# Where y and the screening buffers stand, which x1 stay on the chip, and who rounds the weights

## The chip, the core and the metric

The kernel runs on one core of one Trainium2 chip. The metric is device time in microseconds, from one launch. PE is the matmul engine (PEld its weight loads), DVE, ACT and POOL are the vector, scalar and GpSimd engines, SP is the engine that issues most transfers.

## The reference, cut to what matters

```
x  = x + attn(cond(x))            # x: 32 x 64 x 1024, weights of cond chosen by itok
h2 = x @ W.T + b + coeff[b] * (x @ (2*mask[b] - 1))    # mask: 32 x 1024 x 1024 int32
q  = clip(round(h2 / s), -127, 127),  s = max|h2| / 127   # over the whole of h2
x  = x + bf16(q @ w_int.T) * bf16(s * w_scale) + bias
```

`attn` finds the six largest autocorrelations of each row and adds the shifted rows, weighted by their softmax. The kernel screens for the usual case, in which lag 0 outweighs every other lag and the sum is the row itself: y = cond(x), and x1 = x + y.

## The kernel before

**Pairs and steps.** The 32 batches are handled as 16 pairs of 64 rows each (`PAIRS`, `LAST` = 15). A pair has 16 steps (`STEPS`), one per chunk t = 16p + s of the mask: 128 rows of 1024 int32, half a MB. SP loads two chunks at a time (`load_mask`, 128 loads of 1 MB) into a ring of ten slots (`R`). A slot is loaded again when PE has used it (`sign_used`). ACT or DVE turns the integers in place into +1 and -1 (`convert`, L641 on ACT, L929 on DVE; `by_dve` says which), `LEAD` = 2 steps before PE multiplies them (`difference`, L440). Beside it PE runs x1 times W in three passes per half (`linear`, L467 to L469; 16 halves per pair, `HALVES`, eleven of them in the pair's own steps 5 to 15 and five in the next pair's first steps).

**Each engine's list.** Every engine's instructions stand in an order written out by hand, step by step, and each engine takes them strictly in that order. The lists below name pair p and step s. ACT also issues the loads of x (`load_x`) and the stores of x1 (`store_odd`, `store_even`, `store_late`).

**The screening of the next pair** runs one pair ahead: y on PE (`cond_y`, L375) and ACT (`evac_y`, L603, at s = 15), `folds` on DVE, small matmuls on PE (`fold_transposed` at s = 2, `spectrum`, `odd_correlation`, `count_clear`), `make_x1` on DVE at s = 8 (L906; it counts up `x1_sb`), then `transpose_x1` on PE, the rounded part xs on ACT (`xt_high`, L624) and the rest on DVE (`xt_low`, L916).

**h2.** After eight chunks ACT copies the other batch's part out of PSUM, scaled, into h2 of the pair (`scaled_other_part`, L649), DVE adds the own part (`both_parts`, L936), then x1 times W (`add_linear`). PE turns h2 (`transpose_h2`, L420), DVE puts it back with the second bias (`evac_h2`, L948) and takes its largest value (`abs_max`, L953). All 16 turned pairs stay in `h2t`, one slot of 4 KB per partition each. A late pair's slot is free until that pair's step 9, so the early x1 (`x_late`), `warm`, `row` and `ones_row` lie in late slots.

**Where x1 waits for the last stage.** Three of the 16 pairs keep x1 in `x_keep` (`ON_CHIP`), the last one in `x_odd`. The other twelve are stored to DRAM during the mask stage and read back after it (`STORED`): six odd ones, 6 and 8, and 0, 1, 2, 4 from late slots at the places in `LATE_AT`. The slot that ACT writes next is waited for in `scaled_other_part` (`late_stored`), and POOL waits to clear half of the last slot (L1143).

**W.** Eight parts k of W are loaded in pair 0 (`load_w`). Each is rounded into `w_hi`, by POOL for k = 0 to 3 (L1141) and by ACT for k = 4 to 7 (`weights_high`, L658, at p = 0, s = 9, 12, 15 and p = 1, s = 0), and DVE makes the rest `w_lo` (`weights_low`, L971). `linear` of pair 0 waits for both.

**The last pair.** The second batch's second half is multiplied after all chunks (`last_difference`, L450). Half of the last h2 is turned before that (L555, at s = 13) after `add_last_linear` on DVE (L966), the rest comes through L564. The integer weights are loaded into `w_words` (L341, L344), over `y` and `bias_row`, and widened by DVE (three) and ACT (five) (`integer_weights`, L976 and L654).

**The last stage** starts when the largest value of all h2 is known (L1056 to L1072; PE runs 20 matmuls meanwhile, L366): per pair ACT rounds (L768), DVE clips (L1100, L1103), PE multiplies (L594), ACT and DVE scale and add x1 (L774, L1110, L1115), SP stores.

Of the kernel before, what the change touches and what calls it, by code (L numbers as in the profile page):

```python
# [16 lines left out]
P = 128  # L17
# [19 lines left out]
EVEN_STORED = (6, 8)  # L37
LATE_STORED = (0, 1, 2, 4)
LATE_AT = {(10, 0): 3, (12, 0): 2, (14, 0): 1, (14, 8): 0}
ON_CHIP = (10, 12, 14)  # L40
# [24 lines left out]
SIGNS_AHEAD = 4  # L65

# [59 lines left out]
def adaln_attn_ffn(nc, x_in, itok, mask, cond_w, w2t, wqt, consts, tables, t_eye, out):  # L126
# [5 lines left out]
    with ExitStack() as ctx:  # L132
# [12 lines left out]
        def sem(name):  # L145
# [12 lines left out]
        y = sb("y", [P, L], F32)  # L158
# [13 lines left out]
        odd = sb("odd", [P, HALF], F32)  # L172
        fold = sb("fold", [P, QT], BF16)
        folded_t = sb("folded_t", [P, 2, P], BF16)
        power_t = sb("power_t", [P, 2, P], BF16)
# [12 lines left out]
        bit_u = over("odd", "bit_u", [P, 10, 8], U32)  # L188
        bit, bit_not = (over("odd", name, [P, 10, 8], F32, at) for name, at in (("bit", 320), ("bit_not", 640)))
# [4 lines left out]
        magic = sb("magic", [P, 1], F32)  # L194
        amax, amax_all, zero, rest, quot, xsc, inv_scale, both32 = (
            over("odd", name, [P, 1], F32, 32 * i) for i, name in enumerate(
                ["amax", "amax_all", "zero", "rest", "quot", "xsc", "inv_scale", "both32"]))
        both = over("odd", "both", [P, 1], BF16, 32 * 8)


        x_late = [over("h2t", f"x_late{i}", [P, L], F32, (LAST - i) * 4 * L) for i in range(len(LATE_STORED))]
# [3 lines left out]
        w_words = [over("y", "w_words0", [P, KC // 2, L // 4], I32), over("bias_row", "w_words1", [P, KC // 2, L // 4], I32)]  # L205
# [84 lines left out]
        def high_done(k):  # L290
            return (w_hi_pool, k + 1) if k < KC // 2 else (w_hi_act, k + 1 - KC // 2)
# [71 lines left out]
        def _(pe):  # L363
# [59 lines left out]
            def difference(p, s):  # L423
# [19 lines left out]
                if t == CHUNKS - 1:  # L443
                    last_difference()

# [80 lines left out]
            for p in range(PAIRS):  # L526
                o, n, m = p - 1, p + 1, p + 2
                for s in range(STEPS):
# [21 lines left out]
                    if s == 13 and p == LAST:  # L550
                        pe.wait_ge(before_last_sb, 2)
                        pe.wait_ge(ht_sb, 2 * LAST)
                        for half in range(2):
                            for c in range(4):
                                mm = pe.transpose(quarters(half)[:, c, :], h2t[:, LAST, 4 * half + c, :], eye[:])  # L555
                            mm.then_inc(ht_mm, 1)
# [12 lines left out]
            pe.wait_ge(wq_dve, 3)  # L569
            pe.wait_ge(wq_act, 5)  # L570
# [28 lines left out]
        def _(act):  # L599
# [44 lines left out]
            def scaled_other_part(b):  # L644
                act.wait_ge(sign_used, KC * b + KC)
                r, other_rows = rows_of(b % 2), rows_of(1 - b % 2)
                if LAST - b // 2 < len(LATE_STORED):
                    act.wait_ge(late_stored[LAST - b // 2], 16)
# [57 lines left out]
            for p in range(PAIRS):  # L706
                o, n, m = p - 1, p + 1, p + 2
                for s in range(STEPS):
                    if s == 0 and p == 1:
                        weights_high(7)  # L710
# [24 lines left out]
                    if p == 0 and s in (9, 12, 15):  # L735
                        weights_high({9: 4, 12: 5, 15: 6}[s])
                    if p > 0 or s + LEAD >= SIGNS_AHEAD:
                        convert(STEPS * p + s + LEAD)
                    if s == 0 and p == LAST:
                        side_by_side(p, 0)  # L740
                        scaled_other_part(2 * p - 1)
# [4 lines left out]
                    if p == LAST and s in (12, 13, 14):  # L746
                        act.wait_ge(last_lin, 2)
                        integer_weights(s - 9)
# [3 lines left out]
            integer_weights(6)  # L752
# [36 lines left out]
        def _(dve):  # L789
# [183 lines left out]

            def integer_weights(k):
# [9 lines left out]
            make_x1(0)  # L984
            xt_low(0)
            convert(3)
            folds(1)
            dve.wait_ge(const_sb, 1)
            dve.wait_ge(table_in, 16)
            dve.wait_ge(eye_in, 16)  # L990
            nc.vector.tensor_tensor(both_rows[:], eye[:, 0:C], eye[:, C:P], ALU.add).then_inc(rows_sb, 1)
            dve.wait_ge(rows_sb, 1)
            nc.vector.tensor_scalar(both_rows[:], both_rows[:], const[:, B - 1:B], None, ALU.mult).then_inc(rows_sb, 1)

            for p in range(PAIRS):
                o, n, m = p - 1, p + 1, p + 2
                for s in range(STEPS):
# [4 lines left out]
                    if p == 1 and s == 0:  # L1002
                        weights_low(7)
# [178 lines left out]
```

## Time and profile before

| what | value |
|---|---|
| median of 3 runs | 466.0 us (462.3 to 466.19) |
| profiled execution, its own time | 465.07 us |
| its span, first to last instruction | 463.3 us |
| mean granted clock of PE | 0.987 of full speed |
| busy share of the span: PE, DVE, ACT, POOL | 97%, 68%, 67%, 2% |
| read from DRAM, written to it | 155.03 MB, 14.68 MB |

The profiled execution's time is 1.8 us above its span, the launch's two ends. Times in the rows are microseconds from the span's start. A busy PE is not PE at its peak, since matmuls are pipelined and their ends modelled. The share of DMA is the mean over the core's 16 DMA engines.

### The profile page before, as it was taken

What the parts mean: (1) busy time and instruction counts of PE and PEld (TensorE: products, weight loads), DVE (VectorE), ACT (ScalarE), POOL (GpSimd) and SP (SyncE); (2) the same over time, 40 slices, a digit from 0 to 9 for tenths busy, and PEclk for the clock granted to TensorE, in tenths of its full rate; (3) what the DMA queues carried; (4) which work ended last, traced back from release to release, by engine and by line L of the source; (5) the groups of instructions that cost most, each with busy time, mean ns of one, the idle gap of its engine ahead of it and who ended that gap; (6) DMA issues with size and microseconds to landing.
All of it is one profiled execution on the core that took longest, in us unless ns stands there. A gap on an engine that the chain in (4) does not pass through costs nothing.

```text
span 463.3 us, 5918 instructions
## 1 busy us (share of the span) xinstructions
PE 447.5 (97%) x2073; PEld 319.6 (69%) x2080; DVE 313.6 (68%) x473; ACT 311.2 (67%) x386; POOL 7.1 (2%) x15
## 2 busy tenths in 40 slices
PE   7987899999999999999999999999999999999996
PEld 2565687878787777777777777877787887644443
DVE  1575875757575858575767666767666575788886
ACT  2667677776767676767676776777676657565662
POOL 0210000000000000000000000000000000000000
PEclk9889899999999999999999999999999999999999
DMA  7999999999999999999999999999999996953434
GB/s 283 419 415 417 370 396 376 395 377 418 380 419 404 419 389 421 415 418 393 422 400 419 376 418 397 419 392 415 391 421 392 380 397 271 381 241 137 177 140 183
DMA packets 31117, 170.20 MB, mean 367 GB/s; under 512 B 5731, under 2 KB 6115, under 8 KB 14692
## 3 DMA queue, kind: packets, MB, share of 16 engines
q1 hardware_dynamic: 26674, 154.66, 83.0%
q10 hardware_dynamic: 4402, 15.07, 8.4%
q8 instruction: 17, 0.28, 0.3%
q14 instruction: 24, 0.20, 0.1%
HBM read 155.03 MB, written 14.68 MB: 366 GB/s over the span
## 4 chain that ended last, share of the span: by engine, by line
PE 79%; DMA 13%; DVE 4%; issue 2%; ACT 2%; ACTq 1%; DVEq 0%
PE dif L440 21%; DMA ring_i<-in_mask 12%; PE lin L467 10%; PE lin L468 10%; PE lin L469 10%; PE dif L594 5%; PE ab L375 5%; PE lin L594 3%; PE ab L420 3%; PE ab L413 2%; PE ab L594 2%; PE dif L366 2%; PE ab L389 1%; PE dif L578 1%; DVE w_lo L971 1%
## 5 line engine op out<-in xcount | busy, mean ns | idle before, releaser
L641 ACT ACTIVATE ring<-ring_i 128x1024 fp32r<-128x1024 int32 x161 | 163.9, 1052 | 61.4 <-DMA ring_i<-in_mask 60.6
L440 PE MATMUL dif<-ring,xs 128*128 128x512 f32 x504 | 172.2, 423 | 3.9 <-DVE ring L929 2.0
L440 PEld LDWEIGHTS dif<-ring,xs 128*128 128x128 f32 x504 | 88.2, 191 | 30.4 <-ACT ring L641 7.2
L467 PE MATMUL lin<-w_hi,xw 128*128 128x512 f32 x240 | 95.0, 396 | 2.9 <-DVE w_lo L971 2.9
L468 PE MATMUL lin<-w_lo,xw 128*128 128x512 f32 x240 | 94.8, 395 | 0.0
L469 PE MATMUL lin<-w_hi,xs 128*128 128x512 f32 x240 | 94.3, 393 | 0.0
L929 DVE TENSOR_SCALAR ring<-ring_i 128x1024 fp32r<-128x1024 int32 x95 | 65.6, 696 | 18.3 <-DMA ring_i<-in_mask 17.8
L467 PEld LDWEIGHTS lin<-w_hi,xw 128*128 128x128 f32 x240 | 45.5, 190 | 13.8 <-ACT w_hi L658 2.5
L469 PEld LDWEIGHTS lin<-w_hi,xs 128*128 128x128 f32 x240 | 45.4, 189 | 10.3
L468 PEld LDWEIGHTS lin<-w_lo,xw 128*128 128x128 f32 x240 | 45.5, 189 | 10.2
L936 DVE SCALAR_TENSOR_TENSOR h2t<-dif,const,h2t 64x1024 f32<-64x1024 f32 x31 | 39.7, 1280 | 5.2 <-ACT h2t L649 4.8
L649 ACT ACTIVATE h2t<-dif,const 64x1024 f32<-64x1024 f32 x31 | 34.5, 1112 | 0.8
L635 ACT ACTIVATE xw<-xs 128x512 fp32r<-128x512 f32 x32 | 19.9, 623 | 21.0 <-PE lin L469 21.0
L805 DVE TENSOR_REDUCE other<-ab 128x1 f32<-128x256 f32 x16 | 6.8, 425 | 36.3 <-PE ab L396 36.3
L948 DVE TENSOR_TENSOR h2t<-ab,table 128x512 f32<-128x512 f32 x32 | 21.9, 687 | 7.7 <-PE ab L420 3.9
L943 DVE TENSOR_TENSOR h2t<-lin,h2t 128x512 f32<-128x512 f32 x30 | 20.6, 690 | 5.3 <-PE lin L469 4.7
L624 ACT ACTIVATE xs<-ab 128x512 fp32r<-128x512 f32 x32 | 17.4, 595 | 9.5 <-PE ab L413 9.2
L603 ACT ACTIVATE y<-ab 128x1024 f32<-128x1024 f32 x14 | 14.3, 1024 | 12.6 <-PE ab L375 12.6
L916 DVE TENSOR_TENSOR xs<-ab,xs 128x512 fp32r<-128x512 f32 x32 | 20.5, 681 | 2.9 <-ACT xs L624 2.9
L798 DVE TENSOR_TENSOR odd<-y 128x512 f32<-128x512 f32 x15 | 10.4, 692 | 17.8 <-ACT y L603 17.8
L420 PE MATMUL ab<-eye,h2t 128*128 128x128 f32 x120 | 18.7, 278 | 0.0
L768 ACT ACTIVATE rnd<-h2t,magic,inv_scale 128x1024 f32<-128x1024 f32 x15 | 18.4, 1232 | 0.0
(150 smaller groups left out, 475.7 us busy)
## 6 DMA issues: line engine op xcount, KB each, us to landing
ring_i<-in_mask SPq DMA_DIRECT2D x128, 1024.0 KB, 9.9
back<-x_scratch SPq DMA_DIRECT2D x12, 512.0 KB, 9.4
out<-back SPq DMA_DIRECT2D x12, 512.0 KB, 2.6
w_raw<-in_w2t SPq DMA_DIRECT2D x8, 512.0 KB, 11.2
x_odd<-in_x ACTq DMA_DIRECT2D x7, 512.0 KB, 7.6
x_scratch<-x_odd ACTq DMA_DIRECT2D x6, 512.0 KB, 7.4
x_keep<-in_x ACTq DMA_DIRECT2D x5, 512.0 KB, 8.0
x_late<-in_x ACTq DMA_DIRECT2D x4, 512.0 KB, 7.4
```

Of the source, the lines that this page charges most:

```text
L375: mm = pe.matmul(dst[:, i, :], cond[m % 2][:], x_of(m)[:, i * HALF:(i + 1) * HALF], start=True, stop=True)
L420: mm = pe.transpose(quarters(bank)[:, c, :], h2t[:, o, k, :], eye[:])
L440: mm = pe.matmul(dif[par][:, i, :], lhs, ring[:, t % R, i * HALF:(i + 1) * HALF], start=(c == 0), stop=(c == KC - 1))
L467: pe.matmul(lin[:, i, :], xw[:, k, :], w_hi[:, k, cols], start=(k == 0), stop=False)
L468: pe.matmul(lin[:, i, :], xw[:, k, :], w_lo[:, k, cols], start=False, stop=False)
L469: mm = pe.matmul(lin[:, i, :], lo, w_hi[:, k, cols], start=False, stop=(k == KC - 1))
L594: mm = pe.matmul(dst[:, i, :], q8[:, b, k, :], w_bf(k)[:, i * HALF:(i + 1) * HALF], start=(k == 0), stop=(k == KC - 1))
L641: nc.scalar.activation(ring[:, t % R, :], ring_i[:, t % R, :], ACT.Copy, scale=2.0, bias=-1.0)\
L649: nc.scalar.activation(h2_of(b // 2)[r, :].rearrange("p (n c) -> p n c", n=2), dif[b % 2][other_rows], ACT.Copy, scale=const[other_rows, b ...
L929: nc.vector.tensor_scalar(ring[:, t % R, :], ring_i[:, t % R, :], 2.0, -1.0, ALU.mult, ALU.add)\
L936: nc.vector.scalar_tensor_tensor(out=part, in0=dif[b % 2][r], scalar=const[r, b:b + 1], in1=part, op0=ALU.mult, op1=ALU.add).then_inc(s_sb, 1)
L948: nc.vector.tensor_tensor(h2t[:, o, ks, :], quarters(bank), bias2[:, ks].unsqueeze(2).broadcast_to([P, 4, P]), ALU.add).then_inc(ht_sb, 1)
```

## The change

- `y` and the screening's `odd`, `fold`, `folded_t`, `power_t` move into the last two slots of `h2t`; the small scalars get a place of their own. Two more `x_keep` fit: pairs 6, 8, 10, 12 and 14 now keep x1 on the chip. Pair 4 is stored from `x_keep` at p = 3, s = 15, and 0, 1, 2 from late slots at (12, 0), (10, 0), (8, 0). There are ten stores and ten loads back in place of twelve.
- `scaled_other_part` of pair 14 waits for the last `make_x1`, that of pair 15 and POOL's clearing wait until DVE has widened four parts of the integer weights, which lie over `y`. DVE widens the first at s = 3 of the last pair; it does four, ACT four.
- POOL rounds two parts of W, ACT six (after the conversions of p = 0, s = 2, 5, 8, 11, 13, and the eighth part at s = 15 ahead of the conversion). DVE makes `w_lo` of the first before `xt_low`, of the others at p = 0, s = 0, 2, 6, 9, 12, 14 and 15; `convert(5)` comes ahead of its list; `both_rows` is made in p = 1.
- The turning of the last h2 stands behind all chunks, ahead of `last_difference`; DVE takes the largest value of that part before it copies `last_dif`.

The diff, blank lines and part of the unchanged lines left out:

```diff
@@ -34,10 +34,11 @@
 ODD_STORED = tuple(range(3, LAST, 2))
-EVEN_STORED = (6, 8)
-LATE_STORED = (0, 1, 2, 4)
-LATE_AT = {(10, 0): 3, (12, 0): 2, (14, 0): 1, (14, 8): 0}
-ON_CHIP = (10, 12, 14)
+EVEN_STORED = (4,)
+LATE_STORED = (0, 1, 2)
+LATE_TOP = LAST - 2
+LATE_AT = {(8, 0): 2, (10, 0): 1, (12, 0): 0}
+ON_CHIP = (6, 8, 10, 12, 14)
@@ -63,6 +64,7 @@
 SIGNS_AHEAD = 4
+POOL_WEIGHTS = 2
@@ -155,7 +157,9 @@
         x_keep = [sb(f"x_keep{i}", [P, L], F32) for i in range(len(ON_CHIP))]
-        y = sb("y", [P, L], F32)
+        y = over("h2t", "y", [P, L], F32, LAST * 4 * L)
+        front = (LAST - 1) * 4 * L
@@ -169,10 +173,10 @@
         ones = sb("ones", [P, 1], BF16)
-        odd = sb("odd", [P, HALF], F32)
-        fold = sb("fold", [P, QT], BF16)
-        folded_t = sb("folded_t", [P, 2, P], BF16)
-        power_t = sb("power_t", [P, 2, P], BF16)
+        odd = over("h2t", "odd", [P, HALF], F32, front)
+        fold = over("h2t", "fold", [P, QT], BF16, front + 2048)
+        folded_t = over("h2t", "folded_t", [P, 2, P], BF16, front + 2560)
+        power_t = over("h2t", "power_t", [P, 2, P], BF16, front + 3072)
@@ -185,24 +189,26 @@
         part_sum = sb("part_sum", [P, 2], F32)
-        bit_u = over("odd", "bit_u", [P, 10, 8], U32)
-        bit, bit_not = (over("odd", name, [P, 10, 8], F32, at) for name, at in (("bit", 320), ("bit_not", 640)))
+        bit_u = over("h2t", "bit_u", [P, 10, 8], U32, front)
+        bit, bit_not = (over("h2t", name, [P, 10, 8], F32, front + at) for name, at in (("bit", 320), ("bit_not", 640)))
         magic = sb("magic", [P, 1], F32)
+        scalars = sb("scalars", [P, 72], F32)
         amax, amax_all, zero, rest, quot, xsc, inv_scale, both32 = (
-            over("odd", name, [P, 1], F32, 32 * i) for i, name in enumerate(
+            over("scalars", name, [P, 1], F32, 32 * i) for i, name in enumerate(
                 ["amax", "amax_all", "zero", "rest", "quot", "xsc", "inv_scale", "both32"]))
-        both = over("odd", "both", [P, 1], BF16, 32 * 8)
-        x_late = [over("h2t", f"x_late{i}", [P, L], F32, (LAST - i) * 4 * L) for i in range(len(LATE_STORED))]
+        both = over("scalars", "both", [P, 1], BF16, 32 * 8)
+        x_late = [over("h2t", f"x_late{i}", [P, L], F32, (LATE_TOP - i) * 4 * L) for i in range(len(LATE_STORED))]
         ones_row = over("h2t", "ones_row", [1, P], F32, 9 * 4 * L)
-        w_words = [over("y", "w_words0", [P, KC // 2, L // 4], I32), over("bias_row", "w_words1", [P, KC // 2, L // 4], I32)]
+        w_words = [over("h2t", "w_words0", [P, KC // 2, L // 4], I32, LAST * 4 * L),
+                   over("bias_row", "w_words1", [P, KC // 2, L // 4], I32)]
@@ -288,7 +294,7 @@
         def high_done(k):
-            return (w_hi_pool, k + 1) if k < KC // 2 else (w_hi_act, k + 1 - KC // 2)
+            return (w_hi_pool, k + 1) if k < POOL_WEIGHTS else (w_hi_act, k + 1 - POOL_WEIGHTS)
@@ -440,9 +446,6 @@
                 mm.then_inc(sign_used, 1)
-                if t == CHUNKS - 1:
-                    last_difference()
@@ -547,13 +550,14 @@
                         cond_y(m)
-                    if s == 13 and p == LAST:
-                        pe.wait_ge(before_last_sb, 2)
-                        pe.wait_ge(ht_sb, 2 * LAST)
-                        for half in range(2):
-                            for c in range(4):
-                                mm = pe.transpose(quarters(half)[:, c, :], h2t[:, LAST, 4 * half + c, :], eye[:])
-                            mm.then_inc(ht_mm, 1)
+            pe.wait_ge(before_last_sb, 2)
+            pe.wait_ge(ht_sb, 2 * LAST)
+            for half in range(2):
+                for c in range(4):
+                    mm = pe.transpose(quarters(half)[:, c, :], h2t[:, LAST, 4 * half + c, :], eye[:])
+                mm.then_inc(ht_mm, 1)
+            last_difference()
@@ -566,8 +570,8 @@
-            pe.wait_ge(wq_dve, 3)
-            pe.wait_ge(wq_act, 5)
+            pe.wait_ge(wq_dve, 4)
+            pe.wait_ge(wq_act, 4)
@@ -644,8 +648,12 @@
                 r, other_rows = rows_of(b % 2), rows_of(1 - b % 2)
-                if LAST - b // 2 < len(LATE_STORED):
-                    act.wait_ge(late_stored[LAST - b // 2], 16)
+                if 0 <= LATE_TOP - b // 2 < len(LATE_STORED):
+                    act.wait_ge(late_stored[LATE_TOP - b // 2], 16)
+                if b == 2 * LAST - 2:
+                    act.wait_ge(x1_sb, PAIRS)
+                if b == 2 * LAST:
+                    act.wait_ge(wq_dve, KC // 2)
@@ -706,8 +714,6 @@
                 for s in range(STEPS):
-                    if s == 0 and p == 1:
-                        weights_high(7)
@@ -732,10 +738,12 @@
                         store_late(LATE_AT[p, s])
-                    if p == 0 and s in (9, 12, 15):
-                        weights_high({9: 4, 12: 5, 15: 6}[s])
+                    if p == 0 and s in (15,):
+                        weights_high(7)
                         convert(STEPS * p + s + LEAD)
+                    if p == 0 and s in (2, 5, 8, 11, 13):
+                        weights_high({2: 2, 5: 3, 8: 4, 11: 5, 13: 6}[s])
@@ -745,11 +753,10 @@
                         act.wait_ge(last_lin, 2)
-                        integer_weights(s - 9)
+                        integer_weights(s - 8)
             nc.scalar.activation(last_dif[:, 0:HALF], dif[1][:, 0, :], ACT.Copy).then_inc(last_dif_act, 1)
-            integer_weights(6)
@@ -971,6 +978,12 @@
+            def rows_of_last():
+                nc.vector.tensor_tensor(both_rows[:], eye[:, 0:C], eye[:, C:P], ALU.add).then_inc(rows_sb, 1)
+                dve.wait_ge(rows_sb, 1)
+                nc.vector.tensor_scalar(both_rows[:], both_rows[:], const[:, B - 1:B], None, ALU.mult)\
+                    .then_inc(rows_sb, 1)
@@ -982,15 +995,14 @@
             make_x1(0)
+            weights_low(0)
             folds(1)
+            convert(5)
             dve.wait_ge(eye_in, 16)
-            nc.vector.tensor_tensor(both_rows[:], eye[:, 0:C], eye[:, C:P], ALU.add).then_inc(rows_sb, 1)
-            dve.wait_ge(rows_sb, 1)
-            nc.vector.tensor_scalar(both_rows[:], both_rows[:], const[:, B - 1:B], None, ALU.mult).then_inc(rows_sb, 1)
@@ -999,11 +1011,13 @@
                         add_bias(1)
-                    if p == 1 and s == 0:
+                    if p == 1 and s == 8:
+                        rows_of_last()
+                    if p == 0 and s == 15:
                         both_parts(2 * p - 1)
-                    if p > 0 or s + LEAD >= SIGNS_AHEAD:
+                    if p > 0 or s + LEAD > SIGNS_AHEAD + 1:
@@ -1011,8 +1025,8 @@
                         both_parts(2 * p - 1)
-                    if p == 0 and s in (0, 1, 3, 5, 10, 13, 15):
-                        weights_low({0: 0, 1: 1, 3: 2, 5: 3, 10: 4, 13: 5, 15: 6}[s])
+                    if p == 0 and s in (0, 2, 6, 9, 12, 14):
+                        weights_low({0: 1, 2: 2, 6: 3, 9: 4, 12: 5, 14: 6}[s])
@@ -1031,17 +1045,17 @@
                         folds(m)
-                    if p == LAST and s in (5, 6, 8):
-                        integer_weights({5: 0, 6: 1, 8: 2}[s])
+                    if p == LAST and s in (3, 5, 6, 8):
+                        integer_weights({3: 0, 5: 1, 6: 2, 8: 3}[s])
                 evac_h2(LAST, half, half)
+            dve.wait_ge(ht_sb, 2 * LAST + 2)
+            abs_max_of(h2t[:, LAST, :, 0:C], LAST)
             nc.vector.tensor_copy(last_dif[:, HALF:L], dif[1][:, 1, :]).then_inc(last_dif_dve, 1)
-            dve.wait_ge(ht_sb, 2 * LAST + 2)
-            abs_max_of(h2t[:, LAST, :, 0:C], LAST)
@@ -1136,10 +1150,10 @@
-            for k in range(KC // 2):
+            for k in range(POOL_WEIGHTS):
                 nc.gpsimd.tensor_copy(w_hi[:, k, :], w_raw[:, k, :]).then_inc(w_hi_pool, 1)
-            pool.wait_ge(late_stored[0], 16)
+            pool.wait_ge(wq_dve, KC // 2)
             pool.wait_ge(amax_row_sb, 1)
```

## Rows read from the trace of the kernel before

**Rows 1.** Windows: us; busy of PE, PEld, DVE, ACT, POOL; clock, DMA share, GB/s.

```profile
45.00:47.00 2.00, 0.12 (x1) 0.00 (x0) 1.14 (x1) 1.98 (x3) 0.00 (x0) 1.00 0.97 406
...
49.00:51.00 2.00, 1.57 (x4) 1.32 (x5) 1.94 (x3) 1.46 (x2) 0.00 (x0) 0.50 0.96 397
...
51.00:74.00 23.00, 23.00 (x109) 17.90 (x108) 16.70 (x25) 14.52 (x19) 0.00 (x0) 0.97 0.94 367
...
97.00:120.00 23.00, 23.00 (x111) 17.72 (x110) 15.51 (x24) 16.54 (x22) 0.00 (x0) 1.00 1.00 395
...
350.00:373.00 23.00, 22.90 (x114) 18.23 (x113) 14.42 (x22) 16.30 (x21) 0.95 (x1) 1.00 0.98 379
```

**Rows 2.** Timeline of ACT: start, duration; one y per pair, at step 15.

```profile
186.26 1.03 ACT L603 ACTIVATE y<-ab 128x1024 f32<-128x1024 f32 x1 [1.08 <-PE ab L375]
209.29 1.03 ACT L603 ACTIVATE y<-ab 128x1024 f32<-128x1024 f32 x1 [0.59 <-PE ab L375]
...
349.83 1.01 ACT L603 ACTIVATE y<-ab 128x1024 f32<-128x1024 f32 x1
```

**Rows 3.** Timeline of PE where pair 0 goes over into pair 1.

```profile
47.24 0.47 PE L467 MATMUL lin<-w_hi,xw 128*128 128x512 f32 x1 [2.12 <-DVE w_lo L971]
...
49.43 0.77 PE L467 MATMUL lin<-w_hi,xw 128*128 128x512 f32 x1 [0.80 <-DVE w_lo L971]
...
52.78 0.71 PE L440 MATMUL dif<-ring,xs 128*128 128x512 f32 x2
```

**Rows 4.** Timeline of ACT there.

```profile
42.91 1.06 ACT L641 ACTIVATE ring<-ring_i 128x1024 fp32r<-128x1024 int32 x1 [2.62 <-DMA ring_i<-in_mask]
...
44.78 1.99 ACT L658 ACTIVATE w_hi<-w_raw 128x1024 fp32r<-128x1024 f32 x2
...
47.93 1.06 ACT L641 ACTIVATE ring<-ring_i 128x1024 fp32r<-128x1024 int32 x1
```

**Rows 5.** Timeline of DVE there.

```profile
45.86 1.23 DVE L971 TENSOR_TENSOR w_lo<-w_raw,w_hi 128x1024 fp32r<-128x1024 f32 x1 [2.25 <-ACT w_hi L658]
...
50.64 0.69 DVE L929 TENSOR_SCALAR ring<-ring_i 128x1024 fp32r<-128x1024 int32 x1
```

**Rows 6.** The loads of W, line L309: from issue to landing; the last one's issue.

```profile
DMA to landing us min/median/max: 5.0/11.2/15.4
...
30.51 0.43 SPq L309 DMA_DIRECT2D w_raw<-in_w2t  x1
```

**Rows 7.** Timeline of pair 14: DVE, ACT and PE.

```profile
364.78 1.22 DVE L906 TENSOR_TENSOR x_odd<-x_odd,y 128x1024 f32<-128x1024 f32 x1 [0.59 <-DVE flag L889]
...
366.18 1.99 ACT L641 ACTIVATE ring<-ring_i 128x1024 fp32r<-128x1024 int32 x2
...
370.09 0.70 PE L440 MATMUL dif<-ring,xs 128*128 128x512 f32 x2
```

**Rows 8.** Timeline of the last pair's end: ACT, then DVE.

```profile
386.76 2.01 ACT L641 ACTIVATE ring<-ring_i 128x1024 fp32r<-128x1024 int32 x2 [0.48 <-DMA ring_i<-in_mask]
388.80 1.11 ACT L649 ACTIVATE h2t<-dif,const 64x1024 f32<-64x1024 f32 x1
...
387.92 0.69 DVE L948 TENSOR_TENSOR h2t<-ab,table 128x512 f32<-128x512 f32 x1 [1.90 <-PE ab L420]
389.94 1.28 DVE L936 SCALAR_TENSOR_TENSOR h2t<-dif,const,h2t 64x1024 f32<-64x1024 f32 x1 [1.34 <-ACT h2t L649]
...
393.56 0.68 DVE L966 TENSOR_TENSOR h2t<-lin,h2t 128x512 f32<-128x512 f32 x1
394.16 0.68 DVE L929 TENSOR_SCALAR ring<-ring_i 128x1024 fp32r<-128x1024 int32 x1
```

**Rows 9.** Timeline of PE there.

```profile
394.30 1.09 PE L555 MATMUL ab<-eye,h2t 128*128 128x128 f32 x8 [1.25 <-DVE h2t L966]
...
395.69 2.01 PE L450 MATMUL dif<-ring,xs 128*128 128x512 f32 x8
```

**Rows 10.** Groups by line: count, then busy, mean ns, idle before.

```profile
L1115 DVE TENSOR_TENSOR back<-scaled,back 128x1024 f32<-128x1024 bf16 x12 | 14.7, 1226 | 0.4
```

## The prediction

> **What bounds the kernel now.** I read the windows first, cut by stage, and look at two columns, PE's busy time and DMA's share. In a pair of the middle PE is busy for all 23 us while the DMA engines' share is 1.00, at 395 GB/s [rows 1]: both are full, and either can be the one that sets the pace. The spacing of the y evacuations, one per pair, tells which. Up to 209.29 it is 23.03 us, pair for pair; that is PE's own pace. From 209.29 to 349.83 six pairs take 140.54 us, 2.36 us more than six times 23.03 [rows 2]. There the mask comes late: a pair with a load of x and a store of x1 moves 8.39 + 0.52 + 0.52 = 9.44 MB, and at the 395 GB/s above that is 23.9 us.
>
> Two other stretches are not PE's. In pair 0 the mask, W and x come at the DMA engines' full rate, so PE waits, and its clock with it: it is busy for 0.12 us of the window 45 to 47, and the granted clock of 49 to 51 is 0.50, which is 1.2 GHz in place of 2.4 [rows 1]. In the last microseconds of the mask stage PE waits for DVE. In the last stage nothing of the change is the bound: the addition of x1 that comes back from DRAM has 0.4 us of idle time ahead of it in twelve instructions [rows 10].
>
> **Part 1: the weights in pair 0.** Until ACT converts chunk 16 (the first of pair 1) the masks set the time: ACT waits 2.62 us for that mask and starts at 42.91 [rows 4]. The order of the weights ahead of this can gain nothing, since PE catches up with the mask anyway. What follows can. Before, ACT rounds k = 6 and 7 together from 44.78, 1.0 us each [rows 4]; DVE makes the rest of k = 6 from 45.86 to 47.09 [rows 5]; PE waits 2.12 us for it, then 0.80 us for k = 7 [rows 3].
>
> After, k = 6 is rounded at step 13 and is ready before PE asks. ACT rounds k = 7 alone, from 44.8 to 45.8. DVE has its rest at 47.1, and only then, in its new order, the signs of chunk 17 (0.69 us), at 47.8. PE does chunk 16 and k = 6 until 45.7, and then waits some 2.1 us for chunk 17. So the first wait stays, for signs in place of weights; the second goes. DVE's conversion of chunk 19 started at 50.64, 4.78 us after 45.86 [rows 5]; it now has one w_lo less (1.23) and the signs of chunk 17 more (0.69) in between: 45.9 + 4.78 - 1.23 + 0.69 = 50.1, done at 50.8. PE multiplied chunk 19 at 52.78 [rows 3].
>
> From 47.85 PE has ten large matmuls ahead of chunk 19. Eight of them take 2.01 us at full clock [rows 9], so ten end at 50.4, and PE starts chunk 19 at 50.85: 1.9 us earlier. But the wait ahead of them is as long as before, and after it the clock was at half from about 49 [rows 1]. Before, PE spent 3.35 us between 49.43 and 52.78 on eight such matmuls [rows 3], 1.3 us more than at full clock. Then chunk 19 comes at about 51.6, gain **1.1 us**. I take this, as the same wait stands in the same place. The bounds: at best 1.9. At the low end w_raw of k = 7 is late: it is issued at 30.51, loads of W take 11.2 us in the median and 15.4 at most [rows 6], so it lands between 41.7 and 45.9; ACT wants it at 44.8, so up to 1.1 us can be lost, gain 0.
>
> The Trainium skill (TensorE: Matmul & The Clock Gate, section "HAM oscillation — how this bites in real kernels") says that a wait for data between groups of matmuls lets the clock fall, so that the next group starts slow, each time anew. It speaks against this part, which leaves a wait of that length standing: by it the gain is 1.1 and not 1.9. The trace agrees: 0.50 in the window 49 to 51, after PE had stood still from 45 to 47.
>
> **Does it last?** From here on the chip is full of mask loads. PE 1.1 us ahead needs each mask 1.1 us earlier. In pair 1 the DMA share is 0.94 of 23 us [rows 1], so 1.4 us of idle time is there to be used up: the stream can move by 1.1. If it can't, the six late pairs take the gain back. That is a rival.
>
> **Part 2: the stores.** Twelve become ten. The old ones came at pairs 2, 4, 5, 6, 7, 8 (each at step 15), then at the starts of 10 and 12 and the ends of 10 and 12, and two in pair 14. The new ones come at the ends of 2, 3, 4, 6, the start of 8, the ends of 8, 10, 12 and the starts of 10 and 12. Up to pair 13 that is ten in both; a pair without a store stands at 5 in place of 3. So the 2.36 us of the six late pairs stay, and only the two of pair 14 go: 2 x 0.524 MB at the 379 GB/s of that stretch [rows 1] is 2.8 us by which the last masks can come earlier.
>
> What is late then? At the end ACT converts chunks 250 and 251 from 386.76, having waited for their mask, and only then copies the last pair's other part (388.80); DVE adds at 389.94 after 1.34 us of idle time [rows 8]. With the masks 2.8 us earlier ACT comes to that copy at 387 or before. DVE is then held by the turning of pair 14: its copy of that starts at 387.92 because PE turned it then [rows 8], and ends at 388.6. The addition starts there, 1.3 us earlier than before. What follows on DVE (largest value, two additions of the linear part, the signs of chunks 254 and 255) moves with it, bounded by PE's last linear half: the second addition ends at about 393.0 (before: 394.24), the signs of chunk 255 at 393.7 (before: 394.84) [rows 8].
>
> **Part 3: the later turning.** Before, PE turns h2 at 394.30, then does chunks 254 and 255, and starts the last difference at 395.69 [rows 9]. After, chunk 255 comes first. PE multiplies it at 393.75 to 394.0, turns until 394.85, and does the last difference from there: 0.85 us earlier in place of the 1.2 that DVE would give. With the masks as late as before, the new order is the loss alone: 394.85 + 0.25 + 0.85 = 395.95, 0.26 us later. I take **0.7 us** gain, bounds -0.3 and 1.2. The largest-value reduction that DVE does before its copy costs nothing, as DVE waits for the last difference then; after that, PE's 16 small matmuls are the longer chain.
>
> **At nothing**, with the work that hides it: ACT's new wait in pair 14 (the last x1 is made at 364.78 + 1.22 = 366.0, ACT is there at 364.75, so its conversions move from 366.18 by 1.3 us; the first is used at 370.09 and done at 367.2 + 1.3 [rows 7], 1.6 us to spare). Behind it on ACT stand those conversions and the rounded x1, which waits for PE until later. DVE's fourth widening (0.7 us) falls ahead of 1.90 us of idle time [rows 8], so ACT's and POOL's wait for it ends before they come to it. SP's and POOL's queues change in nothing else. Two loads back less: 0.4 us at most [rows 10]. Without these covers each costs its length, 0.4 to 1.3 us.
>
> **Sum.** 465.07 - 1.1 - 0.7 = **463.3 us** against the profiled execution's own time (span 461.5). That execution lies 0.9 us under the median of the runs shown, 466.0.
>
> **The rivals.**
> 1. *The mask stream doesn't move* (18%): the late pairs run at its pace, the 1.1 us are given back there, 465.07 - 0.7 = 464.4. For it: DMA share 1.00 already in pair 3 to 4 [rows 1]. Against: the idle time of pair 1.
> 2. *The late pairs stop waiting* (15%): the pair without a store now lies two pairs nearer to them, so the arrears of the mask may not reach them. Then up to 2.36 us more go: 460.9. Against: the count of stores up to pair 8 is the same.
> 3. *Slower: DVE stands in front of w_raw 7* (8%). The eighth rest now stands ahead of the signs of chunk 17, the folds and chunk 19 in DVE's list. If two masks (1.05 MB, 2.6 us each at about 400 GB/s) pass that load, ACT and DVE wait till 49, and all of these, and PE, come 4.4 us later: 467.7. It decides from a landing after 46.7, where both gains are used up; SP issues it ahead of both masks, which speaks against it.
> 4. *The end gains nothing* (14%): the ring's slots, not the stores, hold the last masks, and the later turning costs 0.26: 465.07 - 1.1 + 0.3 = 464.3.
>
> **How the numbers follow.** The forecast holds 45%. The range of 459.5 to 467.0 takes in rivals 1, 2 and 4, both parts at their best (461.9) and worst (465.4), and the spread of the runs before; outside it is rival 3 and what I don't see. Runs of this kernel can tell about 1% from no change, here 4.7 us. Faster by that needs 460.4 or less: rival 2 with part 1 at its best, or late pairs that gain more than I see, 0.18. Slower: 0.05, rival 3 with a longer wait. Within: 0.77.
>
> **What would show it.** Right: no weight wait in PE's rows at 47, a wait of about 2 us for DVE's signs of chunk 17; chunk 19 at 51 to 52; the y evacuations 1.1 us earlier from pair 1 to pair 13, with the same 140.5 us from pair 7 to 13; ten stores, none in pair 14; no wait for the mask ahead of ACT's conversions of 250; PE's last difference 1.5 to 2 us earlier than 395.69, and the last stage as long as before. Wrong: a wait for w_raw in ACT's list at 45; a first y of pair 13 that isn't earlier; the last difference later than before.

## The result, and the profile of the changed kernel

| | before | changed |
|---|---|---|
| median of 14 runs each, taken together | 464.49 us | 461.46 us |
| lowest to highest | 462.08 to 466.19 | 460.92 to 462.32 |
| profiled execution, and its span | 465.07, 463.3 | 462.32, 460.5 |
| mean granted clock | 0.987 | 0.999 |

The ratio is 0.9938, with an interval of [0.9918, 0.9958]: 0.6% faster, less than the 1% that the forecast said could be told from no change. The forecast was 463.3 us, its range 459.5 to 467.0. The profiled execution of the changed kernel is the slowest of its 14. Medians and ratios here and below leave out runs that fell in a slower state of the chip: four of the kernel before, and one each of e9, e11 and e12.

I use three marks in every profile below. *Y1* is the y evacuation at step 15 of pair 1 (the expectations quoted below call it the y of pair 2), *y13* the one at step 15 of pair 13, and the *end* is the time from y13 to PE's first matmul with `both_rows`. From there to the span's end every kernel takes 65.7 to 65.8 us. Here y1 goes from 71.12 to 69.01, y13 from 349.83 to 347.89, the end from 47.71 to 46.92. Of the kernel before, y1 on ACT and the matmul that closes the end on PE:

```profile
71.12 1.03 ACT L603 ACTIVATE y<-ab 128x1024 f32<-128x1024 f32 x1 [3.16 <-PE ab L375]
...
397.54 2.05 PE L564 MATMUL lin<-both_rows,last_dif 128*128 128x64 f32 x16
```

Windows of the changed kernel, columns as in [rows 1]:

```profile
45.00:47.00 2.00, 0.58 (x3) 0.15 (x1) 1.35 (x2) 1.95 (x3) 0.00 (x0) 1.00 1.02 422
...
49.00:51.00 2.00, 1.59 (x9) 1.00 (x8) 1.94 (x3) 1.37 (x2) 0.00 (x0) 1.00 1.04 434
51.00:74.00 23.00, 23.00 (x111) 17.73 (x110) 18.42 (x29) 16.07 (x21) 0.00 (x0) 1.00 1.00 404
350.00:373.00 23.00, 23.00 (x114) 18.38 (x113) 15.36 (x23) 15.94 (x22) 0.00 (x0) 1.00 0.95 347
```

Its timeline of PE at the same place, which answers to [rows 3]:

```profile
47.53 0.73 PE L446 MATMUL dif<-ring,xs 128*128 128x512 f32 x2 [1.95 <-DVE ring L936]
50.63 0.73 PE L446 MATMUL dif<-ring,xs 128*128 128x512 f32 x2 [0.41 <-DVE ring L936]
```

The two weight waits are gone, and one of 1.95 us for the signs of chunk 17 stands there. Chunk 19, the second row, is multiplied at 50.63 in place of 52.78. The clock stayed at 1.00 (2.4 GHz) after the wait, where it was 0.50 before. PE still stands for most of 45 to 47 (0.58 us busy, before 0.12). In pair 1 the DMA share went from 0.94 to 1.00: the idle time that the forecast counted on was used.

The y evacuations on ACT, as in [rows 2]:

```profile
69.01 1.03 ACT L607 ACTIVATE y<-ab 128x1024 f32<-128x1024 f32 x1 [1.63 <-PE ab L381]
...
207.34 1.03 ACT L607 ACTIVATE y<-ab 128x1024 f32<-128x1024 f32 x1 [0.48 <-PE ab L381]
...
347.89 1.01 ACT L607 ACTIVATE y<-ab 128x1024 f32<-128x1024 f32 x1
```

From 207.34 to 347.89 it is 140.55 us, as before (140.54): the late pairs still lose about 2.4 us. The chain of waits shows how; start, length, and what the time went to, in pair 8:

```profile
214.78 0.53 PE dif L446 x2
215.33 11.57 DMA ring_i<-in_mask
226.92 0.70 DVE ring L936
227.67 0.74 PE dif L446 x2
```

PE frees a slot of the ring; the load of 1 MB into it lands 11.57 us later, DVE converts, PE has waited. The same four rows come again in pairs 9 and 10 (loads at 238.95 and 262.43).

The last pair's end, ACT, DVE and PE, which answers to [rows 8, 9]:

```profile
383.11 2.01 ACT L645 ACTIVATE ring<-ring_i 128x1024 fp32r<-128x1024 int32 x2 [0.48 <-DMA ring_i<-in_mask]
385.14 1.11 ACT L657 ACTIVATE h2t<-dif,const 64x1024 f32<-64x1024 f32 x1
...
385.95 0.69 DVE L955 TENSOR_TENSOR h2t<-ab,table 128x512 f32<-128x512 f32 x1 [1.90 <-PE ab L426]
386.56 1.27 DVE L943 SCALAR_TENSOR_TENSOR h2t<-dif,const,h2t 64x1024 f32<-64x1024 f32 x1
389.80 0.69 DVE L936 TENSOR_SCALAR ring<-ring_i 128x1024 fp32r<-128x1024 int32 x1 [0.25 <-DMA ring_i<-in_mask]
...
392.08 1.04 PE L558 MATMUL ab<-eye,h2t 128*128 128x128 f32 x8
392.88 2.09 PE L453 MATMUL dif<-ring,xs 128*128 128x512 f32 x8
394.81 2.05 PE L568 MATMUL lin<-both_rows,last_dif 128*128 128x64 f32 x16
```

ACT's copy of the other part starts 37.25 us after y13 (385.14 - 347.89) in place of 38.97. DVE adds right behind its copy of the turned pair, with no wait for ACT. But both engines still wait for masks (0.48 and 0.25 us).

### The profile page after: what moved, and what is told of

Read it like the earlier page. It is cut to its first block, busy times and chain, and to the rows that moved or that the text cites. A ratio compares the mean times of both kernels' runs of the same rounds, so it can differ in the third digit from the quotient of the medians.

```text
span 460.5 us, 5914 instructions
## 1 busy us (share of the span) xinstructions
PE 445.1 (97%) x2073; PEld 316.6 (69%) x2080; DVE 314.0 (68%) x474; ACT 312.5 (68%) x387; POOL 4.1 (1%) x13
## 4 chain that ended last, share of the span: by engine, by line
PE 77%; DMA 16%; DVE 2%; SPq 1%; issue 1%; ACT 1%
PE dif L446 22%; DMA ring_i<-in_mask 16%; PE lin L471 10%; PE lin L470 10%; PE lin L472 10%; PE dif L598 5%; PE ab L381 5%; PE lin L598 3%; PE ab L426 2%; PE ab L419 2%; PE ab L598 2%; PE dif L372 1%; DVE ring L936 1%; PE dif L582 1%; PE ab L395 1%
## 5 line engine op out<-in xcount | busy, mean ns | idle before, releaser
L446 PEld LDWEIGHTS dif<-ring,xs 128*128 128x128 f32 x504 | 87.1, 189 | 36.9 <-ACT ring L645 9.7
L470 PE MATMUL lin<-w_hi,xw 128*128 128x512 f32 x240 | 94.0, 392 | 0.0
```

The lines of the kernel that those rows point to most:

```text
L446: mm = pe.matmul(dif[par][:, i, :], lhs, ring[:, t % R, i * HALF:(i + 1) * HALF], start=(c == 0), stop=(c == KC - 1))
L470: pe.matmul(lin[:, i, :], xw[:, k, :], w_hi[:, k, cols], start=(k == 0), stop=False)
```

## The experiments

All twelve kernels, in three sets. Each set ran on one chip, beside 26 to 35 runs of the kernel before there (medians 463.07, 463.61 and 464.21 us). The ratio, given with its interval, is against those runs, but it isn't the quotient of the two medians; where the two differ in what they say, both are given. Kernels of different sets are compared by ratio and by marks.

### First set: the parts apart

**e1**: the stores, the buffers and the later turning as changed; the weights in the old order.

```diff
-POOL_WEIGHTS = 2
+POOL_WEIGHTS = 4
@@ ACT
+                    if s == 0 and p == 1:
+                        weights_high(7)
-                    if p == 0 and s in (15,):
+                    if p == 0 and s in (9, 12, 15):
...
@@ DVE
-                    if p == 0 and s == 15:
+                    if p == 1 and s == 0:
                         weights_low(7)
```

> The changed kernel with the weights rounded by the engines and at the steps of the kernel before; the places of y, the stores and the later turning stay changed. Theory (the order of the weights at the end of pair 0 gives two thirds of the gain): 0.9 us under the kernel before, 2.0 us over the changed one; PE waits for w_lo near 47 us again, and the granted clock falls to half in some executions, so the times spread over 3 to 4 us as those of before do. Rival (the stores and the end give the gain): as the changed kernel, 3 us under the one before, spread 1.4 us.

Measured: 462.35 us, ratio 0.9985 [0.9963, 1.0006]. That is 0.7 us under the kernel before. The runs spread over 2.4 us, less than expected. The weight wait is back and half clock with it, in a timeline of PE and a window:

```profile
46.71 0.47 PE L470 MATMUL lin<-w_hi,xw 128*128 128x512 f32 x1 [2.07 <-DVE w_lo L978]
```

```profile
47.00:49.00 2.00, 1.98 (x6) 1.08 (x4) 1.93 (x4) 1.98 (x4) 0.00 (x0) 0.51 1.01 422
```

**e2**: the kernel before with the new order of the weights alone.

```diff
+POOL_WEIGHTS = 2
@@ ACT
+                    if p == 0 and s in (2, 5, 8, 11, 13):
+                        weights_high({2: 2, 5: 3, 8: 4, 11: 5, 13: 6}[s])
...
```

> The kernel before with the new order of the weights alone (both_rows made in pair 1 as in the change). Theory: 2.0 us under the kernel before, PE waits 2 us for the signs of chunk 17 and not for w_lo, y of pair 2 evacuated about 2 us earlier, and every later y by the same, up to pair 13. Rival (the mask stream does not move, pairs 7 to 13 give it back): y of pair 2 earlier by 2 us, y of the last pair as before, total within 0.3 us of before.

Measured: 462.43 us, ratio 0.9972 [0.9945, 0.9998]. So by the ratio the weights alone are worth 1.3 us, [0.1, 2.5], and by the medians 0.64; the rest alone (e1) is worth 0.7 us, with an interval that holds zero. The two together, 1.4 to 2.0, come near the changed kernel's 1.8 to 2.9, but neither part alone is sized well. Y1 of e2 was 69.69 after half clock (0.68 and 0.50 in 47 to 51).

**e3**: the changed kernel with the turning back at step 13.

```diff
+                    if s == 13 and p == LAST:
                         pe.wait_ge(before_last_sb, 2)
...
```

> The changed kernel with the last h2 turned at step 13, ahead of chunks 254 and 255, as before. Theory (the later turning costs a little): 0.4 us under the changed kernel; the last difference starts at 392.4 in place of 392.9. Rival (the later turning gives something, since chunks 254 and 255 no longer queue behind the wait for DVE): 0.3 us or more over the changed kernel.

Measured: 461.29 us, ratio 0.9958 [0.9937, 0.9979]; the end mark is 46.17, where the changed kernel has 46.92 and, in a later set, 46.59. Timeline of PE:

```profile
390.23 1.09 PE L558 MATMUL ab<-eye,h2t 128*128 128x128 f32 x8 [0.33 <-DVE h2t L973]
...
391.62 2.00 PE L453 MATMUL dif<-ring,xs 128*128 128x512 f32 x8
393.46 2.05 PE L568 MATMUL lin<-both_rows,last_dif 128*128 128x64 f32 x16
```

PE waits only 0.33 us for the last addition where it waited 1.25 before [rows 9]. With the masks earlier there is little left for the later turning to hide, and it costs some 0.4 us.

**e4**: the changed kernel with two stores more in pair 14, where the kernel before has them.

```diff
+                    if p == 14 and s in (0, 8):
+                        i = s // 8
+                        act.dma_start(x1_dram[ON_CHIP[i]], x_keep[i][:]).then_inc(even_stored, 16)
```

> The changed kernel with two stores of 512 KB more in pair 14, at steps 0 and 8, from the two x1 that stay on the chip (into rows of the scratch that nobody reads). Theory (the end gains because these two transfers are gone): 0.9 us over the changed kernel, ACT's conversions of chunks 250 and 251 wait for their mask until 1 us later. Rival (the ring's slots hold the last masks, not the stores): within 0.2 us of the changed kernel.

Measured: 463.44 us, ratio 1.0003 [0.9983, 1.0024]: the gain over the kernel before is gone. The end mark is 48.20. Timeline of ACT:

```profile
384.53 2.01 ACT L645 ACTIVATE ring<-ring_i 128x1024 fp32r<-128x1024 int32 x2 [0.50 <-DMA ring_i<-in_mask]
386.56 1.11 ACT L657 ACTIVATE h2t<-dif,const 64x1024 f32<-64x1024 f32 x1
```

ACT's copy comes 39.09 us after its y13 (347.47) in place of 37.25. The two stores, 1.05 MB, hold the last masks up by 1.8 us, and the end by 1.3 to 1.6, more than the 0.9 expected. In the same set e4 is 2.15 us over e3, which also saves the later turning's 0.4.

### Second set: how far does a gain in pair 0 carry?

**e5** and **e6** are the changed kernel and the kernel before once more, with no edit.

> The changed kernel itself, beside the kernel before on the same chip, so that its parts can be compared on one chip. Theory (the two removed stores of pair 14 give 1.5 to 2 us, the weights the rest): 461.4, 1.5 to 2 us under the kernel before. If the weights gave 2 us here too, it would be 3 us under it.

> The kernel before itself, for its marks on this chip. Theory (pairs 7 to 13 run at the pace of the mask stream, so that time won at the end of pair 0 is given back there): y of pair 2 about 1 to 2 us later than in the changed kernel, y of the last pair at most 0.7 us later. Rival (the gain of pair 0 lasts): both later by the same, as in the two profiles of the first chip (2.1 and 1.9).

Measured: e5 461.68 us, ratio 0.9961 [0.9942, 0.998]; e6 463.23 us, 1.0011 [0.9985, 1.0037]. On this chip the change is worth 1.8 us. The wait of PE, windows and y of e5, the same program as above:

```profile
47.02 0.73 PE L446 MATMUL dif<-ring,xs 128*128 128x512 f32 x2 [2.02 <-DVE ring L936]
```

```profile
47.00:49.00 2.00, 1.98 (x7) 1.63 (x8) 1.93 (x3) 1.42 (x3) 0.00 (x0) 0.81 0.99 414
49.00:51.00 2.00, 2.00 (x7) 1.29 (x7) 1.94 (x4) 0.54 (x2) 0.00 (x0) 0.50 1.02 426
```

```profile
69.47 1.03 ACT L607 ACTIVATE y<-ab 128x1024 f32<-128x1024 f32 x1 [2.66 <-PE ab L381]
...
349.49 1.01 ACT L607 ACTIVATE y<-ab 128x1024 f32<-128x1024 f32 x1
```

And y of e6:

```profile
70.84 1.03 ACT L603 ACTIVATE y<-ab 128x1024 f32<-128x1024 f32 x1 [3.55 <-PE ab L375]
...
348.43 1.01 ACT L603 ACTIVATE y<-ab 128x1024 f32<-128x1024 f32 x1
```

Here the clock did fall to 0.50 (1.2 GHz) behind the same wait (2.02 us), and y13 is 1.6 us later than in the first profile; e6 has its y13 at 348.43, 1.4 us earlier than the first profile of before. So in this pair the changed kernel's y1 is 1.4 us earlier and its y13 1.1 us *later*. The profile of e5 is the slowest of its twelve runs (463.6 us), and its mask stream was slow: from 74 to 207 us it moved 399 GB/s at a DMA share of 1.00, the first changed profile and both of the kernel before 405 at 1.01. Why is not known. The two windows, of e5 and of the first changed profile:

```profile
74.00:207.00 133.00, 132.68 (x631) 101.72 (x631) 88.62 (x132) 94.20 (x121) 0.00 (x0) 1.00 1.00 399
```

```profile
74.00:207.00 133.00, 133.00 (x633) 102.44 (x631) 89.46 (x134) 94.93 (x121) 0.00 (x0) 1.00 1.01 405
```

One profile more or less moves y13 by more than any term of the forecast. The end is steadier: 46.59 in e5, 47.27 in e6.

**e7**: pairs 0 and 1 are stored at once, in pairs 1 and 2, so that pairs 10 and 12 have one store less.

```diff
-LATE_AT = {(8, 0): 2, (10, 0): 1, (12, 0): 0}
+LATE_AT = {(1, 8): 0, (2, 4): 1, (8, 0): 2}
```

> The changed kernel with the stores of pairs 0 and 1 from their late slots at (1, 8) and (2, 4) in place of (12, 0) and (10, 0), where the DMA engines still have idle time. Theory (the late pairs wait for arrears of the mask that the stores build up): the six y from pair 7 to 13 are 23.03 us apart or nearly so, 1.5 us of waits go, 460.0. Rival (the arrears only come earlier, and the same waits stand in pairs 4 to 9): within 0.4 us of the changed kernel.

Measured: 462.89 us, ratio 0.9979 [0.9955, 1.0003], 1.2 us more than e5; both the theory and its rival missed that. The waits moved. The profile has y13 at 347.67 but is e7's fastest run (461.81), so it doesn't show where the median loses. What each spacing of y has above 23.03 us, pair 2 to pair 13, by kernel, worked out from the timelines of ACT:

```
pair     2     3     4     5     6     7     8     9     10    11    12    13
after  -.01  -.02   .00   .05   .03   .10   .58   .46   .51  -.02   .38   .46
e1      .02  -.03   .03  -.02   .02  -.01   .02  -.02   .06   .03   .79   .67
e5     -.02   .23   .54   .54   .02   .03   .24   .52   .58  -.02   .49   .51
e7      .46   .56   .47   .43   .03   .04   .11   .48  -.02  -.02  -.02   .04
e8     -.02   .08   .51   .49  -.03   .04   .37   .47   .67   .02   .38   .49
e11    -.01  -.01  -.03   .04   .04   .03   .04   .04  -.02  -.02  -.02   .04
```

**e8**: the rest of the eighth part of W behind the signs of chunk 17 and the folds, so that PE's wait in pair 0 becomes shorter.

```diff
@@ DVE
-                    if p == 0 and s == 15:
-                        weights_low(7)
                     if s == 0 and 0 <= o < LAST - 1:
...
                     if s == 15 and m < PAIRS:
                         folds(m)
+                    if p == 0 and s == 15:
+                        weights_low(7)
```

> The changed kernel with the signs of chunk 17 and the folds ahead of the eighth w_lo in DVE's list. PE need not wait for chunk 17; y of pair 2 comes 0.7 to 1.4 us earlier. Theory (late pairs run at the mask stream's pace): y of the last pair within 0.4 us of the changed kernel, total the same within 0.4. Rival (a gain in pair 0 lasts): total 0.7 to 1.4 us lower.

Measured: 461.22 us, ratio 0.9955 [0.9939, 0.9972]. Timeline of PE and of ACT:

```profile
46.78 0.47 PE L470 MATMUL lin<-w_hi,xw 128*128 128x512 f32 x1 [1.19 <-DVE w_lo L978]
```

```profile
67.47 1.03 ACT L607 ACTIVATE y<-ab 128x1024 f32<-128x1024 f32 x1 [0.49 <-PE ab L381]
...
347.30 1.01 ACT L607 ACTIVATE y<-ab 128x1024 f32<-128x1024 f32 x1
```

PE no longer waits for chunk 17 but for the eighth part's rest, 1.19 us in place of 2.02. The clock stays at 1.00. Y1 is 2.0 us earlier than in e5, which had half clock, and 1.5 and 1.2 earlier than in the first changed profile and e3 (69.01 and 68.69), which had full clock. What is left of it at y13 depends on the profile it is held against: 2.2 us against e5 with its slow stream, 0.6 against the first changed profile, nothing against e3. That row:

```profile
347.29 1.01 ACT L607 ACTIVATE y<-ab 128x1024 f32<-128x1024 f32 x1
```

Where the lead goes shows in the table: pairs 4 and 5 wait 0.5 us each in e8 and hardly (0.00 and 0.05) in the first changed profile (in e5 they wait too). The median gains 0.46 us on e5's, between theory and rival.

### Third set: the best version, and who sets the pace

**e9**: e8 and the turning of e3 together. **e10**: e9, with the integer weights' second half loaded and ACT's widening done behind all masks.

```diff
@@ e10, SP
-                    if s == 1 and p == LAST:
+                    if s == 6 and p == LAST:
                         sp.wait_ge(xb_sb, PAIRS)
...
@@ e10, ACT
-                    if p == LAST and s in (12, 13, 14):
-                        act.wait_ge(last_lin, 2)
-                        integer_weights(s - 8)
...
+            act.wait_ge(last_lin, 2)
+            for k in range(KC // 2, KC):
+                integer_weights(k)
```

> The changed kernel with the signs of chunk 17 and the folds ahead of the eighth w_lo, and the last h2 turned at step 13. Theory (the end counts in full, pair 0 for a third or less): 0.4 us from the turning and 0.4 from the signs, 0.8 us under the changed kernel, some 2.6 us under the kernel before. Rival: no better than the turning alone.

> The same, with the second half of the integer weights loaded behind the last mask and widened by ACT after it has copied the last difference. Theory (every half MB ahead of the last mask holds up the mask stage): up to 0.5 us more, since PE's own list for the last two pairs bounds it; no wait for the mask ahead of the conversion of chunk 254. Rival (these bytes are hidden, or ACT's four casts of 1.05 us come into the way of the last stage's first rounding): the same, or up to 0.5 us slower.

Measured: e9 461.20 us, ratio 0.9945 [0.9913, 0.9977]; e10 461.11 us, 0.9927 [0.99, 0.9953]. The end is 46.17 in e9 and 46.16 in e10: the integer weights were in nobody's way. Both beat the kernel before; that they beat the changed kernel rests on the end mark alone (0.4 us), as no set ran them beside it.

**e11**: the changed kernel without the stores of pairs 9 and 11; their places in the last stage take the x1 of pair 3. So it leaves out 1.05 MB of stores.

```diff
+LEFT_OUT = (9, 11)
...
-                    if s == 15 and n in ODD_STORED:
+                    if s == 15 and n in ODD_STORED and n not in LEFT_OUT:
                         store_odd(n)
```

> The changed kernel without the stores of pairs 9 and 11 (what comes back for them is another pair's x1). Theory (pairs 7 to 13 run at the pace of the mask stream, and a transfer of 512 KB costs its 1.3 us there): y of the last pair 1.5 to 2.5 us earlier, all of what the late pairs wait, and the total 1.5 to 2.5 us lower. Rival (PE's own pace or the ring's latency sets it): y of the last pair within 0.5 us.

Measured: 460.67 us, ratio 0.9935 [0.9901, 0.9969]. Its y on ACT:

```profile
68.88 1.03 ACT L608 ACTIVATE y<-ab 128x1024 f32<-128x1024 f32 x1 [1.90 <-PE ab L382]
...
345.36 1.03 ACT L608 ACTIVATE y<-ab 128x1024 f32<-128x1024 f32 x1 [0.66 <-PE ab L382]
```

That is 276.48 us for twelve pairs, 23.04 each, PE's own pace all the way; the chain of waits has no mask load in it. Y13 is 2.5 us earlier than in the first changed profile, as expected. The profiled execution, 459.57, is also its fastest. Of its nine runs compared six lie between 459.57 and 460.88 and three between 462.43 and 463.17, so the median shows less than the trace, its interval overlaps e9's, and the 1.5 to 2.5 us forecast for the total are not shown.

**e12**: without the 28 small loads of `cond` in the loop (16 KB each); later pairs use the weights of the first two.

```diff
-                    if s == 2 and m < PAIRS:
-                        load_cond(m, 0)
-                    if s == 4 and m < PAIRS:
-                        load_cond(m, 1)
```

> The changed kernel without the 28 loads of cond weights after the first two pairs (later pairs take the first two pairs' weights). They are 16 KB each, in rows of 256 bytes, 0.46 MB in all. Theory A (they cost what their bytes cost): 1.1 us of transfers, total 0.5 to 1.1 us lower. Theory B (rows this small cost the DMA engines several times their bytes): the late pairs stop waiting, 2 us or more.

Measured: 462.70 us, ratio 0.9944 [0.9915, 0.9973] (the medians give 0.9967). Twelve pairs took 276.69 us, almost without waits, but PE was late in this execution from the start (y1 at 72.70, against 67.8 to 68.9 in the others of the set; it is the slowest of its nine runs). A late PE needs its masks later as well, so this doesn't tell the small loads' part from the late start's. It stays open.

## Why the prediction was right, and where it wasn't

**Part 1, the schedule, was right.** DVE starts the rest of the eighth part at 45.65 (forecast 45.9), PE gets the signs of chunk 17 at 47.53 (47.85), chunk 19 comes at 50.63 (50.85 at full clock), and the 1.95 us wait for signs took the place of the 2.12 us one for weights. W's last part was not late (rival 3).

**The mis-sized term of part 1 is the half clock.** The forecast took it as certain: "as the same wait stands in the same place". With the old order it came in three profiles of three (before, e1, e6). With the new order, behind waits of 1.6 to 2.0 us, it came in three of eight: e2, e4 and e5, but not in the changed kernel's first profile, e3, e7, e11 and e12. The length of the wait doesn't tell them apart: it fell behind 1.84, 1.99 and 2.02 us and stayed behind 1.60, 1.61, 1.85, 1.92 and 1.95. With the signs first (e8, e9, e10) it came at this place in none. The Trainium skill (TensorE: Matmul & The Clock Gate, section "HAM oscillation — how this bites in real kernels") has the next group start slow behind every wait of a kernel whose waits are longer than these, so it doesn't settle the case; the prediction read it as if it did. The measured gain at y1 was 2.1 us in the first pair of profiles, with full clock, and 1.4 in the second (70.84 to 69.47), with half clock; the forecast had 1.9 and 1.1.

**The weakest step is "Does it last?"**, which said that "the stream can move by 1.1". It held only in part. In the first two profiles it looked right: 2.1 us at y1 and 1.9 at y13, with the idle DMA time of pair 1 used up. In the second pair it did not, since y13 is 1.1 us later with the change. Over all profiles y13 does not follow y1: in nine profiles with the changed buffers (all but before, e2, e6, e11 and e12) y1 lies between 67.5 and 70.0, and y13 between 347.3 and 347.9 in eight of them (e5, the ninth, has 349.5). In e1, y1 is 1.0 us later than in the first changed profile and y13 is the same to 0.05 us; in e8, y1 is 1.2 us earlier than in e3 and y13 the same. The difference goes into waits of up to 0.8 us per pair, which begin in pair 12 in e1 and in pair 4 in e8. That is the mechanism of rival 1: the masks come at their own pace, and a PE that is ahead waits more often. Its full form, nothing kept, is not shown either: e2 measures 1.3 us for the weights alone, though [0.1, 2.5] says little more than its sign. How much of a lead lasts is not settled. The stores are part of the pace: with two taken away (e11) no pair waited, and with two moved forward (e7) the waits moved with them.

**Part 2 was right in its cause.** The two stores of pair 14 are worth 1.3 to 1.6 us at the end (e4); the forecast had 1.2 for DVE's chain, from masks up to 2.8 us earlier. They came 1.7 us earlier. The sign "no wait for the mask ahead of ACT's conversions of 250" was wrong: ACT still waits 0.48 us, so DVE's turned pair and the masks limit together. Rival 4 fell with e4: the stores do hold the last masks. That the late pairs' 2.36 us would stay (against rival 2) was right: 140.55 us. Its count of stores is off in one place: with the change pair 7 has none either, and pair 8 has two.

**Part 3 was right and can be undone.** The later turning costs 0.42 us (46.59 in e5, 46.17 in e3 and e9; 0.75 by the first changed profile's 46.92), forecast 0.35. Net of it the end gained 0.79 and 0.68 us in the two pairs of profiles; the forecast was 0.7.

**The edits put at nothing** cost nothing that shows. ACT's new wait in pair 14 is 2.94 us, more than the forecast's 1.3, since ACT comes to it at 361.4 in place of 364.75; but PE is busy for all 23 us from 350 to 373 (before 22.90), where it stands:

```profile
364.32 1.11 ACT L657 ACTIVATE h2t<-dif,const 64x1024 f32<-64x1024 f32 x1 [2.94 <-DVEq L917]
```

The last stage, with two loads back less, takes 65.7 to 65.8 us in every kernel.

**The sum**, 1.8 us, stands against 1.8 in the second set and 2.9 in the first comparison, each with an interval of about 0.9 us to either side. Its starting point, 465.07, lay 0.6 us over the median of the 14 runs. In the sum the better clock and the lead that lasted only in part work against each other, so that it came out right is in part luck.

## What to carry to other kernels

When PE and the DMA engines are both full, price an edit by the bytes that it moves out of the tight stretch before you price it by how far an engine gets ahead: 1.05 MB of stores were worth 1.3 to 1.6 us where they stood before the last masks, while 1.2 to 2.0 us of lead early on (e8) gave 0.5 in the median. The spacing of one instruction per loop pass, less the engine's own pace, shows in which passes the transfers are the bound, where busy shares of 1.00 on both sides show nothing. An edit that hides a wait should be tried again without its cover once another edit has removed the wait (the later turning).

## What was not expected of the hardware

The granted clock after one and the same wait is not the same from one execution to the next: 1.00 after 1.95 us in one profile of the changed kernel, 0.50 after 2.02 us in the other. And the changed kernel's runs lie closer together, 1.4 us from lowest to highest of 14 where the kernel before has 4.1. The order of the weights may have a part in it, as twelve runs of e2 span 1.0 us and twelve of e1 2.4, but e5, the changed kernel once more, spans 2.6; no run here shows why.
